# One block for the feed-forward stage and the second attention, with its first products moved up and its packs cut by token tile

**Profiler page.** How to read it: one execution, slowest core, us unless ns; L and a number is a source line. 1 busy time by engine, 2 the same in 40 slices (tenths; PEclk the granted TensorE clock), 3 DMA queues, 4 the chain that set the end, 5 groups by cost and what they waited for, 6 DMA issues and landing times. The chain is left out here.

```text
span 942.4 us, 13852 instructions
## 1 busy us (share of the span) xinstructions
PE 858.0 (91%) x4840; PEld 708.3 (75%) x4840; DVE 625.8 (66%) x976; ACT 446.6 (47%) x1196; POOL 277.1 (29%) x213
## 2 busy tenths in 40 slices
PE   5688989896799999899987799999999999999986
PEld 4566767674588888688867688888888888888865
DVE  6878888885574447544455656666666666666795
ACT  3698989895233333333434433333333333343433
POOL 1344535454030000000035223333333333333332
PEclk9899999998899999999998899999999999999998
DMA  8000000000033332333201020302020202010002
GB/s 283 24 23 2 24 1 0 0 2 1 23 103 97 100 100 85 118 133 101 99 23 68 1 112 1 112 1 112 0 111 0 111 0 111 0 45 1 11 1 90
DMA packets 17558, 52.51 MB, mean 56 GB/s; under 512 B 3568, under 2 KB 3568, under 8 KB 15600
## 3 DMA queue, kind: packets, MB, share of 16 engines
q1 hardware_dynamic: 17520, 52.02, 15.8%
HBM read 49.91 MB, written 2.10 MB: 55 GB/s over the span
## 5 line engine op out<-in xcount | busy, mean ns | idle before, releaser
L375 POOL TENSOR_TENSOR a_p<-a_p,a_rinv 128x1024 f32<-128x1024 f32 x64 | 94.6, 1499 | 124.1 <-DVE a_rinv L544 124.1
L415 ACT ACTIVATE a_p<-a_sc,a_nmax 128x256 f32<-128x256 f32 (+1 forms) x256 | 112.9, 449 | 15.2 <-DVE a_nmax L538 14.0
L972 DVE SCALAR_TENSOR_TENSOR f_gated<-f_th,f_ps_g 128x512 f32<-128x512 f32 x28 | 19.2, 687 | 98.2 <-ACT f_th L898 98.2
L1234 POOL TENSOR_TENSOR a_wpl<-a_p_raw,a_wph 128x512 fp32r<-128x512 f32 x32 | 41.2, 1318 | 128.3 <-ACT a_wph L1323 128.3
L220 PE MATMUL a_ps_y<-a_wpl,a_oth 128*128 128x512 f32 x188 | 75.0, 399 | 0.0
L219 PE MATMUL a_ps_y<-a_wph,a_oth 128*128 128x512 f32 x188 | 74.1, 394 | 0.6 <-issue 0.6
L898 ACT ACTIVATE f_th<-f_ps_g 128x512 f32<-128x512 f32 x28 | 16.7, 597 | 120.3 <-PE f_ps_u L221 120.3
L221 PE MATMUL a_ps_y<-a_wph,a_otl 128*128 128x512 f32 x188 | 73.7, 392 | 0.0
L1279 ACT ACTIVATE a_oth<-a_ps_t 128x512 fp32r<-128x512 f32 x46 | 27.5, 598 | 70.8 <-PE a_ps_t L1600 70.8
L701 PE MATMUL a_ps_t<-ident,a_p 128*128 128x128 f32 x384 | 56.6, 285 | 3.6 <-ACT a_pt_k L440 3.6
L1382 DVE TENSOR_REDUCE a_sc<-xr 128x12 f32<-128x1536 f32 (+2 forms) x48 | 58.2, 1213 | 0.6
(11 more groups left out here) (360 smaller groups left out, 2711.1 us busy)
## 6 DMA issues: line engine op xcount, KB each, us to landing
gu_raw<-ffn SPq DMA_DIRECT2D x28, 512.0 KB, 4.1
a_q_raw<-wqkv SPq DMA_DIRECT2D x7, 1536.0 KB, 7.2
a_p_raw<-wproj SPq DMA_DIRECT2D x8, 1024.0 KB, 4.8
d_raw<-ffn SPq DMA_DIRECT2D x28, 256.0 KB, 2.6
a_xs<-hidden SPq DMA_DIRECT2D x4, 512.0 KB, 3.4
x<-hidden SPq DMA_DIRECT2D x1, 2048.0 KB, 13.9
a_q_raw<-wqkv SPq DMA_DIRECT2D x4, 384.0 KB, 3.4
out<-a_q_raw SPq DMA_DIRECT2D x6, 256.0 KB, 2.0
```

The costliest lines, as they stand in the source:

```text
L375: nc.gpsimd.tensor_tensor(p[:, c % 2, :, :], p[:, c % 2, :, :], spread(rinv[:, c % 2, t, :], 2, p.shape[-1]), ALU.mult).then_inc(done, 1)
L415: last = nc.scalar.activation(p[:, c % 2, j, :], s[:, c % 2, j, :], ACT.Exp, bias=nmax[:, c % 2, j:j + 1], accum_out=rsum[:, c % 2, t, j:j ...
L1234: nc.gpsimd.tensor_tensor(wp2[1][:, j, :], p_raw[:, j, :], wp2[0][:, j, :].bitcast(F32), ALU.subtract).then_inc(wp_lo, 1)
```

**Old kernel.**

| What | Before |
|---|---|
| median of three runs | 943.68 us |
| profiled execution | 944.13 us |
| its span | 942.4 us |
| TensorE busy | 858.0 us, 91% |
| VectorE busy | 625.8 us, 66% |
| ScalarE busy | 446.6 us, 47% |
| GpSimd busy | 277.1 us, 29% |
| mean granted TensorE clock | 0.976 |

**Task.**

```
x = layernorm(x + attention0(x))                        # causal, 32 heads of 16, one key/value head
n = x * rsqrt(mean(x*x) + 1e-5) * ln_w
x = layernorm(x + (silu(n @ gate.T) * (n @ up.T)) @ down.T)      # inner size 1792
q, k, v = split(x @ weight_qkv.T)                       # 8 groups of 4 queries, 1 key, 1 value, 128 each
x = layernorm(x + (softmax(causal(q @ k.T / sqrt(128))) @ v) @ weight_proj.T)
w = blocks(w_latent @ dec_w.T + dec_b)                  # decoded to 512 x 512
out = layernorm(x + x @ w.T + bias)
```

**Change tried.** The two blocks become one, with PSUM as one tensor of eight banks, and the feed-forward stage's operand tiles are views of the attention's later ones. A pack is now one token tile (all four blocks of 128 features), not one block of features of three tiles; position 0 is packed ahead of the last chunk's down product. Step 0 takes the positions in the order 1, 2, 3 instead of 3, 2, 1. The keys, values and queries of position 1 and the values of position 0 come before those of positions 2 and 3. ScalarE, not VectorE, writes the last normalisation; the four decodes lie between the first products; GpSimd writes some differences. In the second work item the queries stand ahead of the last two transposes of the first item's outputs. The feed-forward functions move over with new names: `x_high`, `x_low` and `work` become `n_high`, `n_low` and `chunk`.

```diff
-        ps_p = ps("ps_p", [P, 3, 512])
-        ps_t = ps("ps_t", [P, QG * P])
-        ps_y = ps("ps_y", [P, S, D])
-        Q_BANK = {3: 2, 2: 0, 1: 1}
+        banks = ps("banks", [P, 2 * S, 512])
+        ps_p, ps_t, ps_y = banks[:, 0:3, :], banks[:, 3, :], banks[:, S:2 * S, :]
...
+        PACKS = [("z", 0, 0, 0), ("z", 1, 0, 2), ("d", 0, 1, 3), ("x", 0, 1, 1),
+                 ("d", 0, 2, 4), ("x", 0, 2, 5), ("d", 0, 3, 6), ("x", 0, 3, 7),
+                 ("d", 1, 1, 4), ("d", 1, 2, 5), ("d", 1, 3, 6), ("x", 1, 3, 7), ("x", 1, 2, 4), ("x", 1, 1, 5)]
+        DECODE_BANKS = [2, 3, 3, 3]
 
         def pack_parts(i):
 
-            kind, half, k = PACKS[i]
-            bank = pack_bank(i)
-            if kind == "z":
-                return bank.rearrange("p (c n) -> p c n", c=2), [z[:, 2 * k:2 * k + 2, :] for z in z2]
-            return bank[:, 0:R * P], [x[:, k, :] for x in (d2 if kind == "d" else x2)[half]]
+            kind, half, s, bank = PACKS[i]
+            at = P * (half if kind == "z" else s - 1)
+            home = z2 if kind == "z" else (d2 if kind == "d" else x2)[half]
+            return ALL_BANKS[bank].rearrange("p (c n) -> p c n", c=KC), [x[:, :, at:at + P] for x in home]
...
+        def order(n):
+
+            return (1, 2, 3) if isinstance(n, int) and n == 0 else (3, 2, 1)
+
+        Q_BANKS = (2, 0, 1)
...
+            def difference(half, s):
+                nc.gpsimd.tensor_tensor(diff[half][:, s - 1, :], tile(half, s), tile(half, 0), ALU.subtract).then_inc(pdiff_sb, 1)
+
+            pool.wait_ge(first_sb, T)
+            difference(0, 1)
+            gw.q_low(pool, 0, 0)
+            for i in range(2):
+                pool.wait_ge(jvar_sb, i + 1)
+                nc.gpsimd.tensor_tensor(jrstd[:, 2 * i:2 * i + 2], jve[:, 2 * i:2 * i + 2], sh.mhalf[:].broadcast_to([P, 2]),
+                                        ALU.pow).then_inc(jrstd_sb, 1)
+            difference(1, 1)
+            for s in (2, 3):
+                pool.wait_ge(jnorm_sb, 2 * s - 2)
+                difference(1, s)
...
                 kv_copy(n, 0, 0)
-                for kc in range(KC - 1):
-                    high(g, e, kc)
+                if first:
+                    decoded(3)
+                else:
+                    for kc in range(KC - 1):
+                        high(g, e, kc)
                 kv_copy(n, 0, 1)
                 nc.scalar.activation(v02[0][:], ps_p[:, 1, 2 * P:4 * P], ACT.Copy).then_inc(v0_hi, 1)
                 if first:
-                    for i in range(AT_START, len(PACKS)):
+                    for i in range(8, len(PACKS)):
                         x_high(i)
+                    for kc in range(KC - 1):
+                        high(g, e, kc)
...
+            def decoded(k):
+
+                act.wait_ge(w_ps, k + 1)
+                for r in range(2):
+                    i = 2 * k + r
+                    nc.scalar.activation(sh.decoded[:, :, :, i],
+                                         ALL_BANKS[DECODE_BANKS[k]][:, KC * NB * r:KC * NB * (r + 1)].rearrange(
+                                             "p (c b) -> p c b", c=KC),
+                                         ACT.Identity, bias=sh.decb[:, i:i + 1]).then_inc(w_sb, 1)
+
+            def normalised_later(i):
+                act.wait_ge(jshift_sb, i + 1)
+                for k in (2 * i, 2 * i + 1):
+                    nc.scalar.activation(f_tile(1, k), ps_r[:, k, :], ACT.Identity, bias=jshift[:, k:k + 1],
+                                         scale=jrstd[:, k:k + 1]).then_inc(jnorm_sb, 1)
+
+            for i in range(4):
                 x_high(i)
+            normalised_later(0)
+            act.wait_ge(gu_lo, CHUNKS)
+            act.wait_ge(sh.l_in, 16 * DECODER_LOADS)
+            decoded(0)
+            normalised_later(1)
+            decoded(1)
+            for i in range(4, 8):
+                x_high(i)
+            decoded(2)
+            act.wait_ge(d_lo, CHUNKS)
             every_group(act, step)
...
             def work(n, half, before=True):
-                if before:
+                late = isinstance(n, int) and n == 1
+                if before and not late:
                     o_low(n - 1, 1)
                 for i in range(R):
                     products(n, half, i)
-                    if before and i < 2:
+                    if before and not late and i < 2:
                         o_low(n - 1, i + 2)
+                    if late and i == 2:
+                        o_low(n - 1, 2)
                     sums(n, i)
+                    if late and i >= 1:
+                        o_low(n - 1, 2 * i - 1)
                     if not before and i < 2:
-                        for k in range(KC):
-                            x_low(AT_START + KC * i + k)
+                        for k in ((8, 9), (10, 11, 12, 13))[i]:
+                            x_low(k)
...
+            def later_variances(i):
+
+                pair = range(2 * i, 2 * i + 2)
+                dve.wait_ge(r_ps, T * NI * 2 - T + pair.stop)
+                for k in pair:
+                    own.step(nc.vector.bn_stats(jstats[:, k, :], ps_r[:, k, :]))
+                own.settle()
+                for k in pair:
+                    own.step(nc.vector.bn_aggr(jmv[:, k, :], jstats[:, k, :]))
+                own.settle()
+                nc.vector.tensor_scalar_add(jve[:, 2 * i:2 * i + 2], jmv[:, 2 * i:2 * i + 2, 1], LN_EPS).then_inc(jvar_sb, 1)
+
+            def later_shifts(i):
+                pair = slice(2 * i, 2 * i + 2)
+                dve.wait_ge(jrstd_sb, i + 1)
+                nc.vector.scalar_tensor_tensor(out=jshift[:, pair], in0=jmv[:, pair, 0], scalar=-1.0, in1=jrstd[:, pair],
+                                               op0=ALU.mult, op1=ALU.mult).then_inc(jshift_sb, 1)
+
             own.link(nc.vector.memset(sc[:], -1e30))
             own.link(nc.vector.memset(sc[:, :, 0, :], 0.0))
-            for i in range(AT_START):
+            x_low(0)
+            x_low(1)
+            later_variances(0)
+            x_low(2)
+            later_shifts(0)
+            later_variances(1)
+            x_low(3)
+            later_shifts(1)
+            for s in (2, 3):
+                dve.wait_ge(jnorm_sb, 2 * s - 3)
+                nc.vector.tensor_tensor(diff[0][:, s - 1, :], tile(0, s), tile(0, 0), ALU.subtract).then_inc(diff_sb, 1)
+            for i in range(4, 8):
                 x_low(i)
             step(0, 0)
...
+                kind, half, s, _ = PACKS[i]
+                if i == 0:
+                    pe.wait_ge(first_sb, T)
+                    pe.wait_ge(h_sb, CHUNKS - 1)
+                if i == 2:
+                    pe.wait_ge(h_sb, CHUNKS)
+                if kind == "d" and s >= 2 and half == 0:
+                    pe.wait_ge(diff_sb, s - 1)
                 elif kind == "d":
-                    parts = [diff[half][:, s - 1, P * k:P * k + P] for s in range(1, S)]
+                    pe.wait_ge(pdiff_sb, half + s)
+                if i in (5, 7):
+                    pe.wait_ge(jnorm_sb, i - 3)
+                if i >= 8:
+                    pe.wait_ge(xt_lo, i - 3)
+                raw, _ = pack_parts(i)
+                x = diff[half][:, s - 1, :] if kind == "d" else tile(half, s)
+                for kc in range(KC):
+                    last = nc.tensor.transpose(raw[:, kc, :], x[:, P * kc:P * kc + P], sh.ident[:])
+                last.then_inc(xt_ps, 1)
...
+                    transposes(0)
+                    transposes(1)
+                down(first + NI - 1, 1)
...
+            def key_value(half, e, i, s):
+                at = 2 * DH1 * ((s - 1) % 2)
+                return project(ps_p[:, i, at:at + 2 * DH1], [d[:, :, P * (s - 1):P * s] for d in d2[half]], e,
+                               slice(QG * DH1, QKV))
+
+            def first_value(e):
+                for kc in range(KC):
+                    last = product3(nc, ps_p[:, 1, 2 * P:4 * P], [v[:, kc, (QG + 1) * DH1:QKV] for v in wq2[e]],
+                                    [z[:, kc, :] for z in z2], kc == 0, kc == KC - 1)
+                return last
...
-            def work(n, g, half, e, before=True):
+            def work(n, g, half, e):
+                late = isinstance(n, int) and n == 1
                 for i in range(2):
+                    if late:
+                        pe.wait_ge(xt_lo, 11)
                     keys_values(n, half, e, i)
-                if not before:
-                    for i in range(AT_START, AT_START + KC):
-                        transposes(i)
                 for i in range(R):
-                    if before:
+                    if late:
+                        pe.wait_ge(xt_lo, len(PACKS))
+                    if late and i == 2:
+                        transposed(n - 1, 1)
+                    if not late:
                         transposed(n - 1, i + 1)
                     queries(n, half, e, i)
-                    if not before and i == 0:
```

(264 more changed lines are left out.)

350 lines of the change are left out of this document (87 added, 263 removed).

**After the run.** The kernel needs nearly the same time, 0.46% less.

The changed kernel takes 938.78 us (median of six runs, 937.07 to 939.77), the kernel before 942.63 us in the six runs beside it (940.46 to 943.69). The medians lie 3.85 us apart. The recorded ratio of the runs is 0.9954, with a 95% interval from 0.9940 to 0.9968: about 4.3 us less, between 3.0 and 5.7, where 9.7 were forecast. The profiled execution took 939.77 us, its span is 938.0 us.

What follows compares the result with a forecast made beforehand. TensorE was taken to bound the kernel where dense, but to wait on a serial chain around the change. Savings of 3.8 + 6.0 = about 10 us gave 934.0 us, range 929.5 to 939.5 us.

Steps and rivals of the forecast that it cites:

- The main cause: Around 490 to 495 us: the change removes TensorE's first gap, as first products need not wait for the last normalisation.
- The first product: Start of the second attention: first key and value product estimated near 490 instead of 503.00 us.
- The attention weights: End of step 0, first work item: weights estimated near 518.5 instead of 530.2 us, 11.7 us earlier.
- The failed term: Second work item: TensorE's gap waiting for VectorE ends near 535.5 instead of 539.27 us, saving 3.8 us.
- The second term: Second work item: queries and transposes that TensorE did after its restart now come ahead of it, saving 6.0 us.
- The order that the forecast counted as a gain: Second work item: queries ahead of the first outputs' transposes, some 5.6 us of queries; a gap of about 6 us remains.
- The strongest way to the other side: Step 0: short waits hold TensorE's clock at 0.50, products 28 not 14 us, giving about 948 us; chance of slower 0.05.

**Why the prediction was right in direction, with a gain more than twice too large.**

**The main cause was foreseen.** The kernel became faster because the first attention products no longer wait for the last feed-forward normalisation, so TensorE has work where it stood still. Before, it worked 1.34 us of the five from 490 to 495 us; after, 4.35 us, and the next five run at a granted clock of 1.00 instead of 0.50. One wait that holds the first product until the last tile is normalised took the time back to 944.19 us, where the kernel before took 943.34 beside it. The gain lies in the stretch from the last tanh of the feed-forward stage to the end, which the change made 6.97 us shorter; the added wait made it 6.55 us longer again.

**The first product.** The first key and value product of the second attention was forecast near 490 instead of 503.00 us and started at 492.25 us. The changed trace runs 2.57 us late by then (1.54 us from the untouched first attention, 1.03 us from the feed-forward stage); without that it is 489.7 us. This step was right.

**The attention weights.** Those of the first work item were forecast 11.7 us earlier. ScalarE's copies, which use them, started at 523.35 instead of 530.22 us, 6.9 us earlier, or 9.4 us with the late start taken off. Of the 2.3 us that lack, 1.5 us are one VectorE subtraction, 1.73 us against 0.21, which ended at 522.28 us with the last of three GpSimd subtractions (522.21 us). The change had moved them behind the packs, on top of the softmax. With ScalarE's work reordered so that they ran some 7 us earlier, it took 0.21 us again, and the stretch from the last tanh to the end was 0.96 us shorter. The Trainium skill says (SBUF — State Buffer, Who interferes with whom) that a VectorE instruction with two SBUF inputs contends with a GpSimd instruction that reads SBUF, and that the order of issue decides which of the two waits. By that rule the subtraction, with both inputs in SBUF and GpSimd already at work, had to wait; the trace agrees, with 1.73 against 0.21 us. The two VectorE instructions ahead of it, with one input in SBUF each, took 1.75 us beside the same GpSimd work, as before the change (1.76 and 1.75 us). What the other 0.8 us are was not tested.

**The failed term: the restart of TensorE.** In the second work item TensorE waits until VectorE has written low parts of the first item's outputs, and then restarts. The forecast added 3.8 us for an earlier restart to 6.0 us of queries and transposes done ahead of it. The second term was right: from the restart to the second group's first product it took 18.90 us before (539.27 to 558.17) and 12.92 us after (540.89 to 553.81), 5.98 us less. The first was not: the restart came 1.62 us later, which is 0.95 us earlier with the late start taken off, not 3.8. Together 6.9 us, where about 10 were forecast. Without the late start the restart missed its forecast by 2.8 us, and the attention weights ahead of it were already 2.3 us late. With the GpSimd work moved, which brought the weights 1.5 us earlier, the restart came 1.1 us earlier.

**The order that the forecast counted as a gain costs time.** The forecast saw that TensorE, with its queries pulled ahead, would wait for VectorE, and still counted the pulled queries as 6.0 us saved. They are not a net gain. With the old order put back in the second work item the kernel took 934.60 us, and from the last tanh to the end 3.57 us less than the changed kernel. That this lies next to the forecast of 934.0 us is chance, as that was the forecast for the new order. In the new order only the first queries run while the attention weights are made; the second ones stand 4.57 us, until ScalarE has written the twelve weighted copies and then this item's keys and values, a wait that the forecast did not have. The last two transposes of the first outputs then come one after the other, each behind VectorE (2.46 and 1.50 us of standing) with the queries already used up, and the output products behind them run at a granted clock of 0.50. In the old order, where queries stand between the transposes, the stops add up to 6.47 us instead of 8.53; the rest of the 3.6 us was not taken apart.

**What the forecast did not hold.** The feed-forward stage was taken as untouched, but from its first to its last tanh it became 1.03 us longer. A chunk of 36 products takes 8.26 to 8.29 us instead of 8.16 because its tanh, gated and hidden values and the operands made from them lie elsewhere in SBUF. With everything at the old addresses a chunk took 8.16 us, with these alone left at the new ones 8.27.

**The strongest way to the other side** was a granted clock of 0.50 through the first work item, for a loss of 14 us. It did not come: the six stretches of 5 us from 490 to 520 us all show 1.00.

**What to carry to other kernels.**

Work that doesn't depend on the last normalisation of a stage can stand ahead of it, and one added wait shows what that is worth. Work pulled ahead of a wait is only a gain if something is left to fill the next wait: follow the engine to the next dense stretch before counting it. When an off-path engine's work moves, look at what the other engines do at its new time, down to the small instructions, and when operands get new homes, compare the period of the dense loop.

**What the runs showed of the hardware.**

The same loop of 36 products, at a granted clock of 1.00, takes 8.16 us or 8.26 to 8.29 us according to where its tensors lie in SBUF. With the token, gate, up and down operands at their old addresses a chunk still took 8.27 us, with the tanh, gated and hidden values and the down product's second operand put back as well 8.16 us. The PSUM tensor is not the reason: the kernel before, with that change alone, kept 8.16 us. Only 12 of the 36 products read that second operand, yet the starts of the others lie further apart too: with only these tensors elsewhere, the 12 started 0.233 us apart on average and the other 24 0.228 us, unevenly, where all 36 start 0.2267 us apart at the old addresses (8.16 us by 36). What in the addresses does it, and why it reaches products that don't read there, stays open. Which of these tensors matters was not told apart.

The slower loop came with a shorter passage between the two halves of the feed-forward stage. In the three traces with 8.16 us the three chunks around the middle took 31.2 to 31.4 us, in the five with 8.27 us 29.8 to 29.9 us. There the granted clock of the changed kernel stayed at 1.00 behind 3.13 us of standing; before, it showed 0.67 from 382 to 386 us, behind 3.29 us. The other traces of either kind show the same. That the slower loop is what shortens the stop was not tested by itself.
